# Lags 9 to 15 of a decay convolution computed from rounded parts, from the second pass on

### Which function is being tuned?

```python
def causal_ema(b, tau_raw):          # h[t] = alpha * h[t-1] + b[t]
    alpha = jnp.exp(-jax.nn.softplus(tau_raw))
    ...
B, T, E, D = (128, 64, 256, 128)     # shapes of this case
ctx = causal_ema(x, tau_ctx)
wg = jax.nn.sigmoid(jnp.einsum('btc,ec->bte', jnp.concatenate([x, ctx], -1), Wg) + bg)
gated = x * wg
h1 = jax.nn.gelu(jnp.einsum('btc,hc->bth', x, Wn1) + bn1, approximate=False)
mod = 0.5 + jax.nn.sigmoid(jnp.einsum('bth,dh->btd', h1, Wn2) + bn2)
traces = jax.vmap(lambda tau, m: causal_ema(gated * m[..., None], tau))(tau_raws, jnp.moveaxis(mod, -1, 0))
temporal = jnp.einsum('dbtc,dc->btc', traces, jax.nn.softmax(blend, axis=0))
gate = jax.nn.sigmoid(jnp.einsum('btc,ec->bte', temporal, Wtemp) + btemp)
soma = jax.nn.gelu(jnp.einsum('btc,ec->bte', x, Wsoma) + bsoma, approximate=False)
out = jnp.einsum('btc,ec->bte', soma * gate, Wout)      # then a norm over E, added to x
...                                  # and a small adapter chosen by language, with a norm
```

### Which lines change?

The seven weights of lags 9 to 15 get a second copy as a rounded part (made by ScalarE before the first pass) and the rest (made by POOL after its first pass). From the second pass on their matmuls are three products of parts in place of one of plain fp32. The first pass stays as it was, and so does the order of the fills.

```diff
--- before.py
+++ after.py
@@ -190,6 +190,7 @@
         bw = sb("bw", [P, E])[:]
         lagw = sb("lagw", [P, 2, LAGS, E], F32R)
         lagw_far = sb("lagw_far", [P, L - LAGS, E])
+        lagw_far_parts = sb("lagw_far_parts", [P, 2, L - LAGS, E], F32R)
         decT = sb("decT", [P, NI, 2, D])
         pows = sb("pows", [P, 1 + NK * L])
         carrypow = sb("carrypow", [P, 7 * L])
@@ -272,6 +273,8 @@
         mod_loaded = sem("mod_loaded")
         blend_loaded = sem("blend_loaded")
         const_loaded = sem("const_loaded")
+        far_high = sem("far_high")
+        far_low = sem("far_low")
         onehot_loaded = sem("onehot_loaded")
         ids_loaded = sem("ids_loaded")
         pool_const = sem("pool_const")
@@ -473,8 +476,13 @@
                 if s is FIRST and e == 0 and 0 < j < L // 2:
                     pe.wait_ge(act_const, act_step(f"far{j}"))
                 if 0 < j < L // 2:
-                    last = pe.matmul(bank[:, :, 0:NI * j], lagw_far[:, L - j - LAGS, e * P:(e + 1) * P], m[:, :, 0:NI * j],
-                                     start=True, stop=True)
+                    far = L - j - LAGS
+                    if s is FIRST:
+                        last = pe.matmul(bank[:, :, 0:NI * j], lagw_far[:, far, e * P:(e + 1) * P], m[:, :, 0:NI * j],
+                                         start=True, stop=True)
+                    else:
+                        last = split_matmul(bank[:, :, 0:NI * j], lambda a: lagw_far_parts[:, a, far, e * P:(e + 1) * P],
+                                            lambda a: mods[s.par][:, a, :, 0:NI * j])
                 last.then_inc(dve_filled, 1)
 
             def front_gate(s, e, part):
@@ -825,6 +833,7 @@
             one_pass(FIRST)
             pe.wait_ge(const_loaded, 16 * CONST_LOADS)
             pe.wait_ge(dve_const, dve_step("centre4"))
+            pe.wait_ge(far_low, 1)
             one_pass(SECOND)
             for n in range(2, TILES - 2):
                 one_pass(full_pass(n))
@@ -1036,6 +1045,8 @@
             for name in ("far5", "far6", "far7"):
                 lag_weight(name)
             front_soma(FILL, 1)
+            act.wait_ge(act_const, act_step("far7"))
+            act.activation(lagw_far_parts[:, 0, :, :], lagw_far[:], ACT.Copy).then_inc(far_high, 1)
             one_pass(FIRST)
             one_pass(SECOND)
             for n in range(2, TILES - 2):
@@ -1170,6 +1181,8 @@
                 pool.wait_ge(pool_const, POOL_RAW + i + 1)
                 rest(lagw[:, 1, lag, :], lagw_raw[:, i, :], lagw[:, 0, lag, :], pool_const)
             one_pass(FIRST)
+            pool.wait_ge(far_high, 1)
+            rest(lagw_far_parts[:, 1, :, :], lagw_far[:], lagw_far_parts[:, 0, :, :], far_low)
             pool.wait_ge(const_loaded, 16 * CONST_LOADS)
             one_pass(SECOND)
             for n in range(2, TILES - 2):
```

### What does the profiler show before the change?

One profiled execution on the slowest core, in us unless ns is written; L12 is line 12 of the kernel. 1 busy time (PEld: TensorE's weight loads), 2 busy tenths in 40 slices (PEclk: granted clock), 3 DMA queues, 4 the chain that ended last, 5 costly groups with the idle time before them and its releaser, 6 DMA issues.

```text
span 747.4 us, 16393 instructions
## 1 busy us (share of the span) xinstructions
PE 706.2 (94%) x5202; PEld 525.4 (70%) x5202; DVE 606.8 (81%) x1572; ACT 301.1 (40%) x578; POOL 565.7 (76%) x649
## 2 busy tenths in 40 slices
PE   6799999999999999999999999999999999999753
PEld 4576777778677777767777776777777677777541
DVE  5775897888979788897978889797888979788753
ACT  7613525262342526244253624435361443532121
POOL 3756878869787896978789697868969787896833
PEclk9999999999999999999999999999999999999986
DMA  4304123242433324233332414233242423323231
GB/s 127 86 1 138 34 79 120 63 145 59 118 100 84 115 64 143 61 124 94 90 109 73 140 57 128 86 87 112 79 134 59 125 88 97 103 58 132 59 121 57
DMA packets 79061, 70.04 MB, mean 94 GB/s; under 512 B 40308, under 2 KB 66687, under 8 KB 78975
## 3 DMA queue, kind: packets, MB, share of 16 engines
q1 hardware_dynamic: 78830, 68.86, 30.6%
q10 hardware_dynamic: 144, 0.13, 0.1%
HBM read 60.57 MB, written 8.39 MB: 92 GB/s over the span
## 4 chain that ended last, share of the span: by engine, by line
PE 66%; DVE 19%; issue 7%; POOL 3%; ACT 2%; SPq 2%; DMA 1%; DVEq 0%; ACTq 0%; POOLq 0%
PE vbank L443 15%; PE xbank L443 12%; PE xbank L580 7%; PE xbank L570 7%; PE vbank L476 5%; PE vbank L643 4%; DVE prod L1213 3%; DVE stats L1255 3%; DVE xbank L1300 3%; PE vbank L652 3%; DVE xbank L1305 3%; PE abank L596 2%; POOL temporal L1090 2%; PE abank L589 2%; PE abank L528 2%
## 5 line engine op out<-in xcount | busy, mean ns | idle before, releaser
L1090 POOL TENSOR_TENSOR temporal<-temporal,prod 128x480 f32<-128x480 f32 (+14 forms) x480 | 350.6, 730 | 111.7 <-DVE prod L1215 73.3
L443 PE MATMUL vbank<-mods,lagw 128*128 128x512 f32 (+8 forms) x864 | 228.9, 382 | 4.4 <-DVE temporal L1361 1.0
L443 PEld LDWEIGHTS vbank<-mods,lagw 128*128 128x128 f32 x864 | 144.7, 191 | 26.8 <-DVE temporal L1361 9.1
L1213 DVE TENSOR_TENSOR prod<-vbank,g 128x480 f32<-128x480 f32 (+7 forms) x256 | 136.5, 533 | 15.7 <-PE vbank L476 13.5
L443 PE MATMUL xbank<-xs,wg 128*128 128x512 f32 x360 | 96.6, 410 | 0.0
L476 PE MATMUL vbank<-mod,lagw_far 128*128 128x32 f32 (+6 forms) x448 | 91.7, 286 | 0.0
L1339 DVE TENSOR_TENSOR blended<-vbank,bw 128x512 f32<-128x512 f32 x128 | 79.4, 682 | 8.1 <-PE abank L669 6.7
L476 PEld LDWEIGHTS vbank<-mod,lagw_far 128*128 128x128 f32 x448 | 81.5, 191 | 4.6
L1113 POOL TENSOR_TENSOR rows<-y,rows 128x1024 f32<-128x1024 f32 x30 | 70.8, 2379 | 6.7 <-DVE y L1285 6.7
L443 PEld LDWEIGHTS xbank<-xs,wg 128*128 128x128 f32 x360 | 64.4, 189 | 14.5 <-issue 0.3
L1215 DVE TENSOR_TENSOR prod<-vbank,g 128x32 f32<-128x32 f32 (+6 forms) x224 | 62.9, 281 | 0.0
(11 more groups left out here) (140 smaller groups left out, 1150.2 us busy)
## 6 DMA issues: line engine op xcount, KB each, us to landing
rows<-in_rows SPq DMA_DIRECT2D x128, 192.0 KB, 3.2
w<-in_w SPq DMA_DIRECT2D x256, 64.0 KB, 2.6
xT<-in_xT SPq DMA_DIRECT2D x16, 512.0 KB, 3.9
xn<-in_x SPq DMA_DIRECT2D x16, 512.0 KB, 4.1
out_dram<-y SPq DMA_DIRECT2D x15, 512.0 KB, 3.1
blended<-in_wgT SPq DMA_DIRECT2D x1, 512.0 KB, 5.6
out_dram<-y SPq DMA_DIRECT2D x2, 256.0 KB, 2.2
blended<-in_wsT SPq DMA_DIRECT2D x1, 256.0 KB, 4.7
```

Of the source, the lines that this page charges most:

```text
L443: last = pe.matmul(out, w(a), x(b), start=start and i == 0, stop=stop and i == 2)
L1090: pool.tensor_tensor(to, to, frm, ALU.add).then_inc(lags_added, 1)
L1213: last = dve.tensor_tensor(to[:, :, NI * j:HT], bank[:, :, NI * j:HT], g[s.par][:, e, :, 0:HT - NI * j], ALU.mult)
```

### What were the times without the change?

| what | value |
|---|---|
| median of 3 runs | 748.84 us (748.8 to 750.33) |
| profiled execution, its own time | 749.19 us |
| its span in the trace | 747.4 us |
| PE busy, share of the span | 706.2 us, 94% |
| weight loads of PE (PEld, overlap PE) | 525.4 us, 70% |
| DVE busy | 606.8 us, 81% |
| POOL busy | 565.7 us, 76% |
| ScalarE (ACT) busy | 301.1 us, 40% |
| chain that ended last, by engine | PE 66%, DVE 19%, issue 7%, POOL 3% |

### What happened to the run time?

Run time went up by 2.5%.

The kernel went from 749.28 to 768.43 us (768.06 to 770.03 in 4 runs), a ratio of 1.0254 with a 95% interval of 1.0237 to 1.0271: 19 us slower, where 774 us was forecast. Its profiled execution took 770.03 us, with a span of 768.3 us.

A forecast was written before the change was run, and what follows sets the result against it. PE was taken to bound the kernel; one more instruction per far-lag bank (+24 us in 15 passes) plus a one-time wait for the low part (about +2 us) gave about +26 us: 774 us, range 757 to 802 us.

The forecast's parts named there:

- PE bounds the kernel there: Where the change acts, 300 to 345 us, PE is busy 44.79 of 45.00 us, while DVE and POOL have room.
- A floor of some 0.15 us set by loading weights: In the lag banks, each instruction takes some 0.15 us for loading weights; below that, fewer or cheaper columns bring nothing.
- Lag 8 needs 0.61 us for three instructions: The bank of lag 8, with 256 columns alone, needs 0.61 us for three instructions, read as support for a load floor.
- The low part costs PE about 2 us, once: Between first and second pass, PE waits for POOL to make the 1,792-column low part: about +2 us, once.
- The sum: Seven lags cost about 0.8 us, twice a pass, in 15 passes: +24 us; with the low part's +2 us, about +26 us.
- That columns and not loads pace the rounded matmuls: Rival, far lags: columns pace PE, saving some 0.37 us over seven lags, 11 us in all: 738 us; chance of faster 0.12.
- That rounded matmuls under 256 columns run at the plain rate or worse: Slow-side rival, far lags: rounded matmuls under 256 columns run no faster than plain; above 820 us; no chance of its own.

### Why was the prediction right in direction and near in size?

**The main cause.** The kernel is 19 us slower for two reasons. In each of 15 passes PE carries out three instructions in place of two for lags 9 to 15 in each of 14 banks, and a rounded (float32r) matmul costs about 0.11 us there however few its columns. Less what shorter streaming and a shorter wait give back, that is 0.83 us a pass (43.47 to 44.30 us), 12.4 us in 15 passes. And once, PE waits at the second pass for POOL to make the low parts of the weights: 6.2 us by the timelines. The runs bear both out. With the parts made and waited for but not used the kernel took 756.09 us against 749.0 us, 7.1 us once, which leaves 12.3 us of the change's 768.43 us to the loop. With a fourth product added for each of these lags, the lag banks grew by 0.109 us for each new matmul (apart from one wait); and with the rounded matmuls of these lags cut to 32 columns the kernel took 768.28 us, no less than with up to 224.

**"PE bounds the kernel there."** Right for nearly all of a pass, but not at one bank. The second bank of a pass waits until DVE has added the carried sums. DVE comes to that add straight from its own work: from its second scan of the pass on it idles for no more than 0.04 us at a time, and POOL's adds, which it must wait for too, are through at 335.74 us, 0.9 us early. From the start of lag 4 in the second column half to DVE's first such add it is 10.46 us before (314.03 to 324.49) and after (326.16 to 336.62):

```profile
326.37 1.23 DVE L1212 TENSOR_TENSOR_SCAN xbank<-decay,xbank 128x512 f32<-128x512 f32 x1 [0.65 <-PE xbank L446]
...
328.32 7.42 POOL L1101 TENSOR_TENSOR temporal<-temporal,prod 128x384 f32<-128x384 f32 x9 [0.62 <-DVE prod L1228]
...
336.62 0.87 DVE L1374 TENSOR_TENSOR temporal<-temporal,vbank 128x128 f32<-128x128 f32 x4
```

PE's longer way through lags 4 to 8 (10.09 in place of 9.91 us to the start of the next pass's lag 0) runs beside that chain, and the stretch with the wait, from the pass's first matmul to the short matmuls of its second bank, shrank from 1.87 to 1.68 us. The other lag banks grew by 0.98 us a pass; 0.19 us of that was given back here.

**"A floor of some 0.15 us set by loading weights."** That there is a floor under which fewer columns bring nothing was right; its size was too high, and that is the step that missed in the loop. The 0.15 us was read where streaming and not the floor sets the distance: the rounded matmuls of 288 columns there start 0.146 us apart, the two plain (fp32) ones of 224 columns 0.195 us. By the fourth product the floor is 0.109 us. Plain matmuls of 512 columns start 0.429 us apart, 0.84 ns a column, so by the same rule each of the two instructions of a plain matmul costs the larger of 0.109 us and 0.84 ns a column (0.133, 0.16 and 0.187 us for 160, 192 and 224 columns). An estimate from that is 14 x 3 x 0.109 - 2 x 2 x (4 x 0.109 + 0.133 + 0.16 + 0.187) = 0.91 us a pass, against 0.98 us measured and 1.6 us forecast. The three lags with most columns lose almost nothing. The Trainium skill ("TensorE: Matmul & The Clock Gate", section "LDWEIGHTS (loading the stationary operand)") gives a load as the number of its columns over 1.2, in ns: an estimate of 107 ns for 128 columns. The 0.109 us agrees. No run here took away the load and kept the matmul, so that it is the load and not another cost of such a matmul is inferred; but matmuls with weights of 64 columns on 64 streamed ones, which start in pairs, follow each other in 0.034 us on average (32 in 1.08 us), so it is no cost of every instruction.

**"Lag 8 needs 0.61 us for three instructions."** Misread. Lag 8 has no far lag in its bank and did not change. Its record began while the plain matmuls ahead of it were streaming; behind rounded ones it takes 0.46 us. The start of a group isn't where the one before it has finished.

**"The low part costs PE about 2 us, once."** Too low by a factor of three. The subtraction of 1,792 columns took 3.96 us on POOL and began only when POOL's adds of the first pass were through, at 64.8 us. PE was idle for 4.92 us and then ran at a granted clock of 0.50 until 72 us, so that six matmuls took 2.82 in place of 1.84 us; the prediction had neither POOL's queue nor the clock. With the wait a pass later and that pass plain, the kernel took 762.82 us, 5.6 us less than with the change.

**The sum.** 24 us for the loop was nearly twice the 12.3 us, and 2 us for the wait a third of the 6.2 us; the two errors had opposite signs, and the total of 26 us came near the 19 us partly by that, which is luck.

**The two rivals of the prediction.** That columns and not loads pace the rounded matmuls (738 us) is refuted by the kernel whose rounded far matmuls were cut to 32 columns: 768.28 us. That rounded matmuls under 256 columns run at the plain rate or worse (over 820 us) is refuted too: those of 224 columns start 0.12 us apart, where plain ones take 0.195 us, and cutting all to 32 columns gained 0.05 us a pass.

### What carries over to other kernels?

Count instructions, each with its weight load, before columns: where a matmul streams for less time than the floor under it, two instructions made into three cost the third at full price. Measure a floor by adding one instruction, from start to start in the steady loop, and take out the waits: the total here would have said 0.135 us for 0.109 us. A constant made late in the loop by a busy engine costs its duration, the queue ahead of it and the clock that falls during the wait; ask for it a pass later. Making it before that engine's first pass is another way, not tried here.

### What was not expected of the hardware?

Rounded matmuls of 32 and of 224 columns cost the same to within the measurement (768.28 against 768.43 us), while plain ones don't: with those of lags 9 to 15 cut to 32 columns the lag banks, apart from the stretch with the wait, took 0.5 us less a pass. The granted clock from 30 to 45 us was 0.89 in some executions and 0.66 in others, also between two kernels with the same first pass, and the first pass ended up to about 3 us apart; differences under 0.3% of this kernel need a look at the middle passes, which agree within 0.3 us.
